# The second output projection and the sign-weight layers put into one stage, with the first sequence's layers out of the loop

**Profile.** One profiled execution on the slowest core, in us unless ns is written; L12 is line 12 of the kernel. 1 busy time (PEld: TensorE's weight loads), 2 busy tenths in 40 slices (PEclk: granted clock), 3 DMA queues, 4 the chain that ended last, 5 costly groups with the idle time before them and its releaser, 6 DMA issues. The chain is left out here.

```text
span 1275.2 us, 24442 instructions
## 1 busy us (share of the span) xinstructions
PE 1004.6 (79%) x8166; PEld 739.5 (58%) x8167; DVE 672.2 (53%) x1917; ACT 599.8 (47%) x1207; POOL 234.5 (18%) x409
## 2 busy tenths in 40 slices
PE   0004856989774299999999748699999999699998
PEld 0003712333363299999999637477777777254554
DVE  2449575777275511111111086799999994733431
ACT  3334334666622043233332243699999994422221
POOL 5003014534431122222222120020000000200000
PEclk9999958999985599999999969799999999799999
DMA  8991956410091265555555239814040002000000
GB/s 306 427 404 36 307 140 169 117 52 2 3 321 42 83 223 172 195 172 180 187 170 196 94 121 293 238 52 101 3 101 2 2 3 59 1 17 0 16 17 17
DMA packets 79854, 160.74 MB, mean 126 GB/s; under 512 B 18956, under 2 KB 59476, under 8 KB 76436
## 3 DMA queue, kind: packets, MB, share of 16 engines
q1 hardware_dynamic: 75252, 147.27, 35.7%
q0 software_dynamic: 4512, 12.33, 3.0%
HBM read 124.90 MB, written 34.47 MB: 125 GB/s over the span
## 5 line engine op out<-in xcount | busy, mean ns | idle before, releaser
L1887 ACT ACTIVATE experts_h_t<-experts_ps_h,b1c 128x128 f32<-128x128 f32 x312 | 89.2, 368 | 223.2 <-PE experts_ps_h L1839 223.2
L1140 ACT ACTIVATE attn_core_prob<-attn_core_neg,attn_core_row_min 128x512 f32<-128x512 f32 x256 | 173.9, 718 | 3.7 <-DVE attn_core_row_min L1184 3.6
L1184 DVE CUSTOM_DVE_ANT_0 attn_core_neg<-attn_core_ps_s,neg_rel 128x512 f32<-128x512 f32 x256 | 168.9, 682 | 12.4 <-PE attn_core_ps_s L1084 10.6
L1093 PE MATMUL attn_core_ps_t<-ident,attn_core_prob 128*128 128x128 f32 x1024 | 159.7, 279 | 0.6 <-ACT attn_core_prob L1140 0.4
L1839 PEld LDWEIGHTS experts_ps_h<-experts_x_t,feed_w_of 128*128 128x128 f32 x1248 | 146.2, 193 | 2.5 <-issue 0.6
L1839 PE MATMUL experts_ps_h<-experts_x_t,feed_w_of 128*128 128x128 f32 x1248 | 146.5, 276 | 0.3 <-DVE experts_x_t L1908 0.3
L1850 PE MATMUL experts_ps_y<-w_all,experts_h_t 128*128 x624 | 141.0, 379 | 0.0
L1093 PEld LDWEIGHTS attn_core_ps_t<-ident,attn_core_prob 128*128 128x128 f32 x1024 | 118.8, 142 | 36.0 <-ACT attn_core_prob L1140 25.1
L975 DVE CUSTOM_DVE_ANT_0 attn_core_junk<-attn_core_ps_s,neg_causal 128x384 bf16<-128x384 f32 (+3 forms) x256 | 109.1, 484 | 45.3 <-PE attn_core_ps_s L844 45.0
L1850 PEld LDWEIGHTS experts_ps_y<-w_all,experts_h_t 128*128 128x128 f32 x624 | 115.6, 190 | 14.1
L926 ACT ACTIVATE attn_core_prob_t<-attn_core_ps_t 128x512 f32<-128x512 f32 (+1 forms) x176 | 90.1, 556 | 61.9 <-PE attn_core_ps_t L866 61.3
(11 more groups left out here) (241 smaller groups left out, 1599.2 us busy)
## 6 DMA issues: line engine op xcount, KB each, us to landing
feed_w_of<-in_L_ffn_w SPq DMA_DIRECT2D x39, 1024.0 KB, 4.8
embed_ring<-in_L_tok_weight SPq DMA_DIRECT2D x16, 2000.0 KB, 15.1
qk_scratch<-attn_qk_parts SPq DMA_DIRECT2D x32, 384.0 KB, 5.0
attn_q<-qk_scratch SPq DMA_DIRECT2D x6, 1536.0 KB, 9.4
attn_k<-qk_scratch SPq DMA_DIRECT2D x6, 1536.0 KB, 15.4
qk_scratch<-attn_qk_parts SPq DMA_DIRECT2D x32, 256.0 KB, 4.5
w_all<-in_L_ffn_w SPq DMA_DIRECT2D x8, 1024.0 KB, 11.9
qk_scratch<-attn_qk_parts SPq DMA_DIRECT2D x32, 128.0 KB, 4.7
```

Source lines behind the costliest of these rows:

```text
L1093: last = nc.tensor.transpose(ps_t[n % BANKS][:, kt * P:(kt + 1) * P], prob[:, slot, kt * P:(kt + 1) * P], ident[:])
L1140: nc.scalar.activation(prob[:, slot, 0:width[i]], neg[:, slot, 0:width[i]], ACT.Exp, bias=row_min[:, slot:slot + 1], scale=-1.0).then_inc( ...
L1184: nc.vector.tensor_tensor_reduce(neg[:, slot, 0:width[i]], ps_s[n % BANKS][:, 0:width[i]], neg_bias[:, lo:lo + width[i]], 1.0, BIG, ALU.ad ...
L1887: last = nc.scalar.activation(h_t[:, s, m, :], ps_h[s][m // PER_BANK][:, m % PER_BANK, :], ACT.Relu, bias=b1c[:, bass.ds(e * HC + m, 1)])
```

**Old kernel.**

| what | value |
|---|---|
| median of three runs | 1279.87 us |
| the profiled execution's own time / its span | 1276.98 us / 1275.2 us |
| TensorE busy | 1004.6 us, 79% of the span |
| VectorE / ScalarE / GpSimd busy | 672.2 / 599.8 / 234.5 us |
| share of the ended-last chain, matmuls of layers one and two (L2001) | 11% |
| share of that chain, matmuls of layer three (L2019) | 2% |

**Task.**

```python
def _L1_attn_ref(x, Wqkv, bqkv, Wout, bout, rel_pos_bias):
    ...
    out = jnp.einsum('bhqk,bhkd->bhqd', probs, v)
    out = jnp.transpose(out, (0, 2, 1, 3)).reshape(B, S, D_MODEL)
    return out @ Wout + bout

def _L1_ffn_ref(x, k0, k1, k2, s0, s1, s2):          # k0 512x1024, k1 1024x1024, k2 1024x256, booleans
    def _conn_dense(kernel_bool, x):
        return x @ jnp.where(kernel_bool, 1.0, -1.0)
    h = jnp.concatenate([x, -x], axis=-1)
    h = s0 * _conn_dense(k0, h)
    h = jax.nn.relu(h) * 2
    h = s1 * _conn_dense(k1, h)
    h = jax.nn.relu(h) * 2
    h = s2 * _conn_dense(k2, h)
    return h
...
h = h + _L1_attn_ref(_layernorm(h, axis=-1), ...)
h = h + _L1_ffn_ref(_layernorm(h, axis=-1), ...)
```

**Modification.** One stage takes the place of two. The projection's operations move into the signs stage as they were, with its four output tiles now in two PSUM banks and the semaphores per pair of tiles; the transposes' buffers are those of the layers. VectorE takes the first sequence's statistics between the adds of sequences 0 and 1, normalises it behind the adds of 1, makes the sign factors ahead of the adds of 2, and `diff`, `wa` and the low parts of the turned rows ahead of those of 3. TensorE turns the normalised rows ahead of the projection of sequence 3 and begins the layers when all sixteen adds are done. The three scales are loaded ahead of the bits. Sequence 0's layers stand outside the loop, which now runs sequences 1 and 2; three rows of `wb` and the statistics of sequences 1 to 3 stand between its low parts on VectorE. (`rows_out_stage` is deleted whole.)

```diff
-def rows_out_stage(nc, name, ident, output, resid, prefetch=()):
...
-def signs_stage(nc, name, ident, resid, bits0, bits1, bits2, s_all, bits_in, bits_all, out):
+def out_and_signs_stage(nc, name, ident, output, resid, loads, bits0, bits1, bits2, s_all, bits_in, out):
...
+    bits_all = 16 * len(loads)
     with st:
+        wf, rows_all = output.wf, output.rows
+        x_t = st.sb("x_t", [P, 2, DC, SEQ], F32)
...
-        ps_y = [st.ps(f"y{i}", [P, D]) for i in range(2)]
+        halves = [st.ps(f"y{i}", [P, 2, D]) for i in range(2)]
+        ps_y = [halves[i][:, 0] for i in range(2)]
+        out_x = [[ps[DC * x + c] for c in range(DC)] for x in range(2)]
+        out_y = [halves[j // 2][:, j % 2] for j in range(TPS)]
+        head_ready, out_turned, x_ready = st.sem("head_ready"), st.sem("out_turned"), st.sem("x_ready")
+        out_ps, out_left = st.sem("out_ps"), st.sem("out_left")
...
+                for on_chip, dram in loads:
+                    sp.dma_start(on_chip, dram).then_inc(bits_in, 16)
...
+                for i in range(TPS):
+                    output.heads_over_sums(SEQS - 1, i).then_inc(head_ready, 1)
                 norm.inverse_deviation(nc, pool)
                 pool.wait_ge(bits_in, bits_all)
                 nc.gpsimd.tensor_scalar(wc[:], bits2[:], 2.0, -1.0, ALU.mult, ALU.add).then_inc(wc_r, 1)

...
+                def turn_heads(b):
+                    if b >= 2:
+                        pe.wait_ge(x_ready, count(DC * (b - 1)))
+                    for j in range(TPS):
+                        if b == SEQS - 1:
+                            pe.wait_ge(head_ready, count(j + 1))
+                        for c in range(DC):
+                            last = nc.tensor.transpose(out_x[b % 2][c][:, j * P:(j + 1) * P],
+                                                       rows_all[:, TPS * b + j, c * P:(c + 1) * P], ident[:])
+                    last.then_inc(out_turned, 1)
+
+                def project(b):
+                    pe.wait_ge(x_ready, count(DC * b + DC))
+                    for j in range(TPS):
+                        if b and j % 2 == 0:
+                            pe.wait_ge(out_left, count(TPS * (b - 1) + j + 2))
+                        for c in range(DC):
+                            last = nc.tensor.matmul(out_y[j], x_t[:, b % 2, c, j * P:(j + 1) * P], wf[:, c, :],
+                                                    start=c == 0, stop=c == DC - 1)
+                        if j % 2:
+                            last.then_inc(out_ps, 1)
+
...
-                turn.on_tensor(nc, pe, 0, lambda j: xn[:, j, :], ident)
+                output.wait(pe)
+                turn_heads(0)
+                for b in range(SEQS):
+                    if b + 1 < SEQS:
+                        turn_heads(b + 1)
+                    else:
+                        turn.on_tensor(nc, pe, 0, lambda j: xn[:, j, :], ident)
+                    project(b)
                 pe.wait_ge(wa_r, count(1))
-                with pe.Fori(0, SEQS - 1) as b:
+                pe.wait_ge(out_left, count(TILES))
+                layers(0, True)
+                with pe.Fori(1, SEQS - 1) as b:
                     layers(b, True)
                 layers(SEQS - 1, False)

             @block.scalar
             def _(act):
+                for b in range(SEQS):
+                    act.wait_ge(out_turned, count(b + 1))
+                    if b >= 2:
+                        act.wait_ge(out_ps, count(TPS // 2 * (b - 1)))
+                    for c in range(DC):
+                        nc.scalar.activation(x_t[:, b % 2, c, :], out_x[b % 2][c][:], ACT.Copy).then_inc(x_ready, 1)

                 act.wait_ge(coefs_r, count(2))
                 act.wait_ge(bits_in, bits_all)
                 for k in range(ON_ACT):
                     nc.scalar.activation(wb[:, k, :], bits1[:, k, :], ACT.Identity, bias=wb_off[:, 0:1],
                                          scale=wb_mul[:, 0:1]).then_inc(wb_r, 1)
-                    if k == ON_ACT // 2:
+                    if k == 0:
                         turn.on_scalar(nc, act, 0)

...
-                with act.Fori(0, SEQS - 1) as b:
+                layers(0, True)
+                with act.Fori(1, SEQS - 1) as b:
...
-                norm.statistics(nc, dve, tile, 0)
+                def add(b):
+                    for j in range(TPS):
+                        n = TPS * b + j
+                        dve.wait_ge(out_ps, count(n // 2 + 1))
+                        v.tensor_tensor(resid[:, n, :], out_y[j], resid[:, n, :], ALU.add).then_inc(out_left, 1)
+
+                def statistics(b):
+                    dve.wait_ge(out_left, count(TPS * b + TPS))
+                    norm.statistics(nc, dve, tile, b)
+
+                add(0)
+                statistics(0)
+                add(1)
+                dve.wait_ge(norm.rstd_ready, count(1))
+                normalise(0)
                 dve.wait_ge(bits_in, bits_all)
...
+                add(2)
+                chain(v.tensor_tensor(diff[:], bits0[:, 0], bits0[:, 1], ALU.subtract))
+                v.tensor_scalar(wa[:], diff[:], sign[:, 0:1], None, ALU.mult).then_inc(wa_r, 1)
+                turn.on_vector(nc, dve, 0)
+                add(3)
                 chain(v.tensor_tensor(size[:], sign[:], s_all[:], ALU.mult))
                 chain(v.tensor_tensor(size01[:], size[:, 0:1], size[:, 1:2], ALU.mult))
                 chain(v.tensor_tensor(factor[:], size01[:], s_all[:, 2:3], ALU.mult))

                 v.tensor_scalar(factor64[:], factor[:], 8.0 / EIGHTH, None, ALU.mult).then_inc(factor_r, 1)
-                chain(v.tensor_tensor(diff[:], bits0[:, 0], bits0[:, 1], ALU.subtract))
-                v.tensor_scalar(wa[:], diff[:], sign[:, 0:1], None, ALU.mult).then_inc(wa_r, 1)
-                dve.wait_ge(norm.rstd_ready, count(1))
-                normalise(0)
-                norm.statistics(nc, dve, tile, 1)
-                turn.on_vector(nc, dve, 0)
-                dve.wait_ge(coefs_r, count(2))
-                for k in range(ON_ACT, HC):
-                    v.tensor_scalar(wb[:, k, :], bits1[:, k, :], wb_mul[:, 0:1], wb_off[:, 0:1], ALU.mult, ALU.add
-                                    ).then_inc(wb_r, 1)
-                norm.statistics(nc, dve, tile, 2)
-                norm.statistics(nc, dve, tile, 3)
-                dve.wait_ge(norm.rstd_ready, count(SEQS))
                 dve.wait_ge(factor_r, count(1))

+                def low(b, which, m):
+                    g = (ga, gb)[which]
+                    dve.wait_ge(hi_ready, count(2 * HC * b + HC * which + m + 1))
+                    v.scalar_tensor_tensor(out=g[1][:, m, :], in0=ps[m % 4][:], scalar=0.0, in1=g[0][:, m, :],
+                                           op0=ALU.max, op1=ALU.subtract).then_inc(lo_ready, 1)
+
+                def rows_of(b):
+                    dve.wait_ge(stored, count(16 * b))
+                    for j in range(TPS):
+                        dve.wait_ge(y_ps, count(TPS * b + j + 1))
+                        v.scalar_tensor_tensor(out=rows[:, j, :], in0=ps_y[j % 2], scalar=factor64[:, 0:1],
+                                               in1=resid[:, TPS * b + j, :], op0=ALU.mult, op1=ALU.add
+                                               ).then_inc(y_ready, 1)
+
                 def layers(b, more):
-                    for which, g in enumerate((ga, gb)):
+                    for which in range(2):
                         if which:
                             dve.wait_ge(y_ps, count(TPS * b))
                         for m in range(HC):
-                            dve.wait_ge(hi_ready, count(2 * HC * b + HC * which + m + 1))
-                            v.scalar_tensor_tensor(out=g[1][:, m, :], in0=ps[m % 4][:], scalar=0.0, in1=g[0][:, m, :],
-                                                   op0=ALU.max, op1=ALU.subtract).then_inc(lo_ready, 1)
+                            low(b, which, m)
                         if more and not which:
                             normalise(b + 1)
                     if more:
                         turn.on_vector(nc, dve, b + 1)
-                    dve.wait_ge(stored, count(16 * b))
-                    for j in range(TPS):
-                        dve.wait_ge(y_ps, count(TPS * b + j + 1))
-                        v.scalar_tensor_tensor(out=rows[:, j, :], in0=ps_y[j % 2][:], scalar=factor64[:, 0:1],
-                                               in1=resid[:, TPS * b + j, :], op0=ALU.mult, op1=ALU.add
-                                               ).then_inc(y_ready, 1)
-
-                with dve.Fori(0, SEQS - 1) as b:
+                    rows_of(b)
+
+                dve.wait_ge(coefs_r, count(2))
+                for m in range(HC):
+                    low(0, 0, m)
+                    if ON_ACT + m < HC:
+                        k = ON_ACT + m
+                        v.tensor_scalar(wb[:, k, :], bits1[:, k, :], wb_mul[:, 0:1], wb_off[:, 0:1], ALU.mult, ALU.add
```

(36 more changed lines are left out.)

**Effect.** New time over old: 0.9927, so faster.

The kernel after takes 1268.82 us (median of six runs, 1268.44 to 1273.47), against 1278.46 us (1277.65 to 1283.42) for the kernel before in six runs: a ratio of 0.9927, 95% interval 0.9911 to 0.9943. It is 9.6 us faster. The profiled execution took 1268.52 us with a span of 1266.7 us; TensorE's busy time is 1001.8 us against 1004.6 before, for the same 8166 matmuls, so the gain isn't less work but less standing and less time at the low clock.

What follows compares the result with a forecast made beforehand. The prediction took the start of TensorE's unbroken stretch to bound the kernel: layer two's first chunk ends at about 1098.5 instead of 1111.3, a gain of 12.8 us, giving 1267 us, with a range of 1263 to 1271.5.

Steps and rivals of the forecast that it cites:

- What bounds the kernel there: Layers: TensorE alone carries the chain from 1104.44 us; only its earlier entry counts, and later sequences cost what they did.
- VectorE as the pace of the first layer: Layer one: VectorE is slower, 9.5 us from about 1088.5 against 6.9 us of matmuls; last low part at 1098.
- The clock at the layers: Start of the layers, about 1087: TensorE has idled only some 2.5 us, so the full clock is expected.
- GpSimd's late `wc`: Beside layer two: GpSimd's wc, made late, fits by a microsecond or so.
- from the same start: Projection: VectorE followed from the same start as before, its adds of sequence 2 ending near 1081.
- The sum: Layer two's first chunk ends at about 1098.5 and not 1111.3, a gain of 12.8 us.
- What could have gone the other way: Longer sequence 0 code and late wc stall TensorE, clock falls at layers' start: 13 us or more back, 1281; slower 0.02.

**Why the prediction was right, and where one term failed.**

The main cause of the outcome: VectorE's preparation no longer stands in front of TensorE. Kernels that took up the change step by step show it. Putting both stages into one and leaving the order of work alone gave 1281.5 us, against 1278.6 before: no gain. Moving VectorE's first statistics, normalising, factors, `diff` and `wa` under the projection brought it to 1276.6 us. Taking sequence 0's layers out of the loop, so that `wb` and the statistics of the other sequences stand between its low parts, brought it to 1268.8 us. So the largest share, 7.8 us by times and 8.2 us in the traces, is that of the interleaved first layers. Of these 8.2 us, 2.6 are a clock that fell behind TensorE's stand of 4.1 us in the kernel without them.

- **What bounds the kernel there.** The prediction said that only the start of TensorE's unbroken stretch counts and that later sequences cost the same. They do: from the end of the first sequence's first two layers to the start of the last operation it is 134.27 us before (1269.96 - 1135.69) and 134.27 us after (1260.90 - 1126.63). Its reading that TensorE stands from 1102.8 in the kernel before is of a matmul's start; that matmul ended at 1103.20. The sum doesn't use it.
- **VectorE as the pace of the first layer.** The prediction put the eight low parts, three rows of `wb` and one statistics at 9.5 us against 6.9 us of layer-one matmuls. They took 8.6 us (1093.18 to 1101.79), as a low part takes 0.60 us and not 0.70 where the next operation follows at once. VectorE was the slower one, but TensorE hardly stood: in the 10.9 us from its first layer matmul it did layer one and the first chunk of layer two, 48 matmuls, which at 0.216 us are 10.4 us.
- **The clock at the layers.** It expected the full clock after a pause of about 2.5 us. The pause was 2.07 us and the granted clock 1.00, where the kernel before had 0.50 (1.2 GHz) in its first layer, behind pauses of 9.2 and 2.1 us around the eight transposes. The outcome came true, but the reason was too weak, and there was luck in it: with sequence 0 in the loop the pause was 2.42 us, and the clock was 0.50 from 1093.2 to 1096.4. At the low clock a 512-column matmul follows the last in 0.43 us, at the full one in 0.22. The Trainium skill, "TensorE: Matmul & The Clock Gate", section "Wait — 56ns, not 53.3ns?", gives 426.7 and 215.7 ns from start to start for that size, and the traces agree.
- **GpSimd's late `wc`.** Forecast to fit by a microsecond: it was made at 1126.09 and first used at 1127.34.
- **The step that failed: "from the same start".** The sum let the projection begin where it had begun and dropped the old boundary of about 2.3 us. But the merged stage is of the kind that raises its semaphores to one and takes a second barrier, and the projection stage was not, so the boundary wasn't removed but moved forward. The first transpose came 3.26 us behind the start of attention's last operation and not 0.58, and behind a TensorE pause of 3.71 us the granted clock was 0.61 and then 0.50, so the sixteen transposes took 3.37 us and not 1.94. Together the entry cost 3.8 us: with the raises inside the block and no second barrier, the first transpose came after 0.57 us, the clock was 1.00, and the tail of the kernel was 3.80 us shorter (1266.0 us). With the old order of work the same edit gave 3.78 us, and a tail 2.04 us shorter than before the change, at a time that can't be told from before (1277.05 us).
- **The sum.** It promised 12.8 us. From attention's last operation to the last one of VectorE the kernel got 10.07 us shorter, which is 12.8 less 3.8 for the entry and 1.1 more of slack. Of the slack, about 0.5 us lay ahead of the layers: without the entry's cost they began 21.6 us behind attention's last operation (1087.11 - 1065.52), where the forecast has 22.1 (1087 - 1064.93). The other 0.6 us lay behind their start, 10.9 us in place of 11.5 to the end of layer two's first chunk. Of the 10.07 us the profiled spans show 8.5, since attention ended 1.0 us later in that trace and the last store took 0.6 us longer (5.80 against 5.24 us from the start of the last VectorE operation to the end); the medians show 9.6. The predicted 1267 lay 1.8 us below the measured 1268.82, inside the range, and a part of that nearness is luck: the gain was put 3.2 us too high, but it was taken off 1279.87, the median of three runs, while six runs of that kernel gave 1278.46.
- **What could have gone the other way.** The prediction feared that the longer straight-line code and the late `wc` would stall TensorE and that the clock would fall at the layers' start. Straight-line code and `wc` stalled nothing that the trace shows, and the clock at the layers stayed full. A fallen clock did cost time, but at the stage's entry.

**What to carry to other kernels.**

When two stages are merged, check what each one's entry costs and which kind the merged one is: a boundary's price can move to a worse place instead of vanishing, here in front of work that had begun at once. Order the work of the slower helper engine by what the critical engine waits for first, one piece at a time between its deliveries, and put what only later rounds need behind it; a loop that must be uniform prevents this, so its first pass may be worth writing out. A stand of a few microseconds on TensorE costs twice where its clock falls behind it: at the stage's entry, removing the wait gave back both.

**What the runs showed of the hardware that was not expected.**

- A stage entry that raises semaphores one after the other on GpSimd and then takes a barrier isn't free. The boundary with 20 raises took 2.28 us (1084.04 to 1086.32 before), and the entry with 25 took 2.96 us from the end of the last reciprocal to the first transfer's issue (1066.20 to 1069.16 after); an entry without raises and second barrier took 0.28 us (1065.78 to 1066.06 with the raises inside the block). If all of the rest were the raises', it would be an estimated 0.10 to 0.14 us for each, from these three; the barrier's part isn't separated. With 21 raises moved behind GpSimd's scaling of the heads' rows, its next operation started 2.30 us behind the start of that scaling, against 2.29 us without them: there they took no time that shows.
- Whether the clock fell wasn't settled by the pause alone. In the kernel after TensorE stood 2.07 us and the layers ran at 1.00. With sequence 0 in the loop it stood 2.42 us, began at 0.98, and then had 0.50 from 1093.2 to 1096.4 while it was busy all the time. Why isn't shown. In that kernel TensorE then stood 4.1 us, waiting for VectorE's low parts, and the clock was 0.50 for the 5.2 us behind it; from 1106.6 on, with sequences 0 to 2 in the loop and no such wait, it was 1.00. The Trainium skill, "TensorE: Matmul & The Clock Gate", section "Loop structure matters more than you think", says that the loop nest decides whether matmuls stay at the full clock, with a long wait ahead of each matmul as its bad case. Here too it was the waits that went with the low clock, and not the loop as such.
